# First attention of a gated Flamingo stack: the two heads of a pair on 64 rows each instead of masked queries on 128 rows

## The chip, the cores and the metric

One core of a Trainium2 chip runs the whole network as one program. The metric is the device time of one execution in microseconds (us); lower is better. Several executions of each kernel are taken and their median is compared.

## The reference, cut to what matters

The network has four layers. Each adds to `x` (8 batches, 112 tokens, 256 features) a gated cross attention and a gated feed-forward part. The change is in the cross attention of layer 0 alone: 16 heads of 64, queries from `x`, keys and values from a context of 375 tokens and one extra ("null") key and value. Queries and keys are divided by their length over the 64 features of a head, and the scores are scaled by 8:

```python
q = l2_normalize(q) * q_scale              # 8 x 16 heads x 112 x 64
k = l2_normalize(k) * k_scale              # 8 x 16 heads x 376 x 64
scores = einsum('bhqd,bhkd->bhqk', q, k) * 8.0
out = softmax(scores) @ v                  # then the output projection and a layer norm
```

All of it is in float32. The other three attentions and the self-attention in layer 0's feed-forward part have heads of 16.

## The kernel before

`network` (L1788) calls one stage after another; each is a block that all engines enter and leave together. `attention` (L248) is written for all five attentions; the first call has `kind == "cosine"`, tag `a0`, 16 heads (`H`), 8 batches (`B`).

**Layout.** With heads of 64, two heads share the 128 partitions: head 2i has its 64 features on partitions 0 to 63, head 2i+1 on 64 to 127. `kT` (keys, 128 x 8 pairs x 376) and the normalised queries come out of transposes in this form. `qm` (L405) holds the queries once per head: in `qm[:, k, :]` the 64 rows of the other head are zero, so a matmul over all 128 rows (L642) gives the scores of head k alone. The zeros come from the multiplication with `head_mask` (L833), 128 x 2, which is 8 times the product of the two gains on the head's own rows and zero on the others (`null_row`, L1026; `mask2`, L1943).

**Order of the work.** All four compute engines walk the same slots: for batch n, slot k = 0 to 15 (`slot`, L654 for TensorE, L754 for ScalarE, L912 for VectorE). TensorE issues in slot k:

1. the scores of head k into PSUM bank k % 4 (`scores`, L623); before head a it waits until the exponential of head a - 4 has been made, since that one read the same bank;
2. a first "piece" of the projections of batch n + 1 or of the end of batch n - 1 (L658);
3. the three transposes of the probabilities of head k - 4 (`transposes`, L595, matmuls at L601). They go through one PSUM bank only (`PT_BANKS` is `(4,)`), so they wait until VectorE has copied the last head's transposes out (L599);
4. a second piece (L664);
5. in odd slots the outputs of heads k - 7 and k - 6 (`outputs`, L605, matmuls at L618). The two heads are written to partitions 0 to 63 and 64 to 127 of one bank and so use 64 columns of the array each.

VectorE takes in each odd slot the maximum over the scores of the pair (L917), evicts its pieces, and copies the transposed probabilities (L902); ScalarE makes the exponentials one slot behind (L734) and evicts the other pieces.

**The pieces** of one batch (L286 to L300): c0, c1 (context transposes, slot 1), q0, q1 (slot 2), k0 to k5 (slots 3 to 6), v0 to v5 (slots 7 to 10), a0, a1 (query transposes, slots 10 and 11, evicted by L833 into `qm`), t0 to t7 (key transposes, slots 11 to 15). R0, R1 and O (reciprocal sums and output projection of the batch before) stand in slots 4, 6 and 7. Each q, k or v piece is two float32 matmuls of 512 columns, each a or t piece is four or three short transposes. Slot 0 has no piece. The last batch has only R0, R1 and O. There are two PSUM banks for pieces, in turn. The pieces of batch 0 are made ahead of the loop (L647).

A float32 matmul appears in the trace as two records, each with its own weight load (LDWEIGHTS), so one head's scores are two MATMUL records of 376 columns. The lines that matter:

```python
# scores, L634 to L645
if not (isinstance(a, int) and a < 4):
    pe.wait_ge(probs_ready, a - 3)
...
    last = nc.tensor.matmul(ps[0:TQ, k % 4, 0:nk], qm[p][:, k, :], kT[p][:, k // per_half, :], start=True, stop=True)
...
last.then_inc(scores_ready, 1)
# outputs, L615 to L620
for t, (at, kt) in enumerate(tiles):
    for j in range(per_set):
        h = s * per_set + j
        last = nc.tensor.matmul(ps[j * width:j * width + hd, OUT_BANK, (s % 4) * TQ:(s % 4 + 1) * TQ],
                                v[p][0:kt, t, h * hd:(h + 1) * hd], probsT[0:kt, h % 8, t * TQ:(t + 1) * TQ],
```

Of the kernel before, what the change touches and what calls it, by code (L numbers as in the profile page):

```python
# [19 lines left out]
ALU = mybir.AluOpType  # L20
# [3 lines left out]
B, TQ, D = 8, 112, 256  # L24
N = B * TQ
P = 128
KD = D // P
CK, KT = 375, 125
H = 16
# [218 lines left out]
def attention(nc, core, tag, kind, A, x, gate, xn, xnT, before, out=None, trickle=None):  # L248
# [14 lines left out]
    ps, ident = core["ps"], core["ident"]  # L263
# [63 lines left out]
    with ExitStack() as c:  # L327
        def sb(name, shape):
            return c.enter_context(nc.sbuf_tensor(f"{tag}_{name}", shape, FP32))
# [9 lines left out]
        else:  # L339
# [2 lines left out]
            rows = A["wo"].rearrange("(s j r) n -> j r s n", j=per_set, r=hd)  # L342
            for j in range(per_set):
                loads.append((wo[j * width:j * width + hd, :, :], rows[j]))
        mask = sb("mask", [P, per_half])
        loads.append((mask[:], A["mask"]))
        if not raw:
            wq, wk, wv = sb("wq", [P, KD, inner]), sb("wk", [P, KD, inner]), sb("wv", [P, KD, inner])
# [21 lines left out]
        if cosine:  # L370
            qk_gain = sb("qk_gain", [P, 2])
            loads += [(qk_gain[:, 0:1], A["q_scale"]), (qk_gain[:, 1:2], A["k_scale"])]
            ctx_gain, ctx_offset = sb("ctx_gain", [P, KD]), sb("ctx_offset", [P, KD])
            loads += [(ctx_gain[:], A["ctx_gain"]), (ctx_offset[:], A["ctx_offset"])]
            head_mask = sb("head_mask", [P, per_half])
            cmv, crs = sb("cmv", [KT, 3 * B, 2]), sb("crs", [KT, 3 * B])

            ss, norm, inv_norm = sb("ss", [KT, 4 * H]), sb("norm", [KT, 4 * H]), sb("inv_norm", [KT, 4 * H])
            zero.append(ss[:])
# [18 lines left out]
        if split:  # L398
            fp32r = lambda n, shape: c.enter_context(nc.sbuf_tensor(f"{tag}_{n}", shape, FP32R))
            k_high, k_low = [[fp32r(f"k_{part}{p}", [P, KD, wide]) for p in range(2)] for part in ("high", "low")]  # L400
            qm_high, qm_low = [[fp32r(f"qm_{part}{p}", [P, H, TQ]) for p in range(2)] for part in ("high", "low")]
            q_high, q_low = fp32r("q_high", [P, KD, TQ]), fp32r("q_low", [P, KD, TQ])
            q_full = q_rot if rope else sb("q_full", [P, KD, TQ])
        else:
            qm = [sb(f"qm{p}", [P, H, TQ]) for p in range(2)]  # L405
        probs = sb("probs", [TQ, 4, nk])
        probsT = sb("probsT", [KT + 1, 8, NT * TQ])
        nmax, sums, inv = sb("nmax", [TQ, 2, H]), sb("sums", [TQ, 2, H]), sb("inv", [TQ, H])
# [109 lines left out]
        def _(pe):  # L518
# [104 lines left out]
            def scores(n, k, p):  # L623
                a = H * n + k
                if k == 0:
                    if Q:
                        for b in range(PBS):
                            pe.wait_ge(piece_read[b], before_timeline(n, in_bank(b)) + 1)
                    if raw:
                        pe.wait_ge(ctx_ready[p], 8 * n + (8 if p else 16))  # L630
                    if split:
                        pe.wait_ge(qm_ready, 2 * n + 2)
                        pe.wait_ge(low_ready, 4 * n + 4)
                if not (isinstance(a, int) and a < 4):  # L634
                    pe.wait_ge(probs_ready, a - 3)
                if split:
                    q, keys = (qm_high[p][:, k, :], qm_low[p][:, k, :]), (k_high[p][:, k // per_half, :], k_low[p][:, k // per_half, :])
                    nc.tensor.matmul(ps[0:TQ, k % 4, 0:wide], q[0], keys[0], start=True, stop=False)  # L638
                    nc.tensor.matmul(ps[0:TQ, k % 4, 0:wide], q[0], keys[1], start=False, stop=False)  # L639
                    last = nc.tensor.matmul(ps[0:TQ, k % 4, 0:wide], q[1], keys[0], start=False, stop=not rope)  # L640
                else:
                    last = nc.tensor.matmul(ps[0:TQ, k % 4, 0:nk], qm[p][:, k, :], kT[p][:, k // per_half, :], start=True, stop=True)  # L642
                if rope:
                    last = nc.tensor.matmul(ps[0:TQ, k % 4, 0:nk], one_row[:], hidden[:, n, :], start=False, stop=True)
                last.then_inc(scores_ready, 1)  # L645
# [6 lines left out]
                    piece(name, 0, -1, 1)  # L652

            def slot(n, k, p, first, last):  # L654
                if k < H:
                    scores(n, k, p)
                todo = list(pieces(k, n, first, last))
                for name, m, line in todo[:1]:  # L658
                    piece(name, m, line, p)
                if k >= S_LAG or not first:  # L660
                    transposes_at = k - S_LAG
                    if transposes_at < H:
                        transposes(H * n + transposes_at, transposes_at % H)
                for name, m, line in todo[1:]:  # L664
                    piece(name, m, line, p)
                if k >= PV_LAG:
                    if k - PV_LAG < H:
                        outputs(n, k - PV_LAG, p)
                elif not first:
                    outputs(n - 1, k - PV_LAG + H, 1 - p)  # L670
# [116 lines left out]
        def _(dve):  # L787
            def piece(name, m, line, p):
# [41 lines left out]
                        nc.vector.tensor_tensor(rows, rows, bcast(inv_norm[:, i * H:(i + 1) * H], 2, hd), ALU.mult).then_inc(scaled, 1)  # L830
                elif kind == "a":
                    dve.wait_ge(piece_ready, made(name, line))
                    read(nc.vector.tensor_tensor(qm[p][:, 8 * i:8 * i + 8, :].rearrange("p (i j) q -> p i j q", j=2),  # L833
                                                 bcast(bank[:, 0:4 * TQ].rearrange("p (i q) -> p i q", q=TQ), 2, 2),
                                                 bcast(bcast(head_mask[:], 1, 4), 3, TQ), ALU.mult))
                elif kind == "q" and not rope and not cosine:
                    dve.wait_ge(piece_ready, made(name, line))
                    if split:
                        for half in range(KD):
                            last = nc.vector.tensor_scalar(q_full[:, half, :], bank[:, half * TQ:(half + 1) * TQ],  # L840
                                                           bq[:, half:half + 1], None, ALU.add)
                        read(last)
                        dve.wait_ge(piece_read[b], value)
                        split_queries(q_full[:], m, p)
                        return
                    for half in range(KD):
                        last = nc.vector.scalar_tensor_tensor(qm[p][:, half * per_half:(half + 1) * per_half, :],
                                                              bcast(bank[:, half * TQ:(half + 1) * TQ], 1, per_half), bq[:, half:half + 1],
                                                              bcast(mask[:], 2, TQ), ALU.add, ALU.mult)
                    read(last)  # L850
                elif kind == "v" and not cosine:
                    kt = tiles[i][1]
                    dve.wait_ge(piece_ready, made(name, line))
                    if i == 0 and not (isinstance(m, int) and m < 2):
                        dve.wait_ge(heads_ready, SETS * (m - 1))
                    read(nc.vector.tensor_tensor(v[p][0:kt, i, :], bank[0:kt, 0:D], bv[0:kt, :], ALU.add))
                elif kind == "r":
                    dve.wait_ge(piece_ready, made(name, line))
                    read(nc.vector.tensor_tensor(q_rot[:], bank[:, 0:KD * TQ].rearrange("p (k q) -> p k q", k=KD),
                                                 bcast(sinq[:], 1, KD), ALU.mult))  # L860
                    dve.wait_ge(piece_read[b], value)
                    dve.wait_ge(q_cos_ready, m + 1)
                    nc.vector.tensor_tensor(q_rot[:], q_rot[:], q_cos[:], ALU.add).then_inc(rot_steps, 1)
                    dve.wait_ge(rot_steps, m + 1)
                    split_queries(q_rot[:], m, p)
                elif kind == "s":
                    dve.wait_ge(piece_ready, made(name, line))
                    read(nc.vector.tensor_tensor(k_sin[:, i, :], bank[:, 0:nk], sink[:], ALU.mult))
                    dve.wait_ge(piece_read[b], value)
                    dve.wait_ge(k_cos_ready, KD * m + i + 1)  # L870
                    nc.vector.tensor_tensor(kT[p][:, i, 0:nk], kT[p][:, i, 0:nk], k_sin[:, i, :], ALU.add).then_inc(kT_ready, 1)
# [1008 lines left out]
def layouts(i):  # L1880
# [59 lines left out]
    r["same_head"] = (rows[:, None] // 64 == rows[None] // 64).astype(f32)  # L1940
    r["before"] = (np.arange(8)[None] < np.arange(8)[:, None]).astype(f32)
    own = lambda hd: (rows[:, None] // hd == np.arange(P // hd)[None]).astype(f32)
    r["mask2"], r["mask_quarter"], r["mask_one"], r["mask_eighth"] = 8 * own(64), own(16) / 4, own(16), own(16) / 8  # L1943
    r["mask2"], r["mask_quarter"], r["mask_eighth"] = [r[n].astype(f32) for n in ("mask2", "mask_quarter", "mask_eighth")]
    rot = np.zeros((P, P), f32)
    even = rows[::2]
# [21 lines left out]
```

## Time and profile before

| what | value |
|---|---|
| median of 3 runs | 2327.77 us (2325.82 to 2328.49) |
| the profiled execution, own time | 2330.31 us |
| its span, first to last instruction | 2328.5 us |
| TensorE busy | 1912.5 us (82%) |
| VectorE busy | 1402.6 us (60%) |
| ScalarE busy | 803.7 us (35%) |
| loop of the first attention, first scores to last outputs | 117 to 531 us of the span |

Engines: PE is TensorE's matmuls, PEld its weight loads, DVE VectorE, ACT ScalarE, POOL GpSimd. A row of the groups reads: line, engine, operation, what it writes <- reads, shapes, count | busy time, mean ns of one | idle time of the engine before them and who ended it. A row of the timeline reads: start, length, engine, line, operation, operands, how many merged; its length is that of the modelled ends, so the distance between two starts is the better measure of what a group costs TensorE. The windows view gives the busy time of each engine in a stretch, the granted TensorE clock (PEclk, 1.00 is 2.4 GHz) and the DMA share.

### The profile page before, as it was taken

To read this page: it belongs to the slowest core of one execution; us is meant where nothing else is said; L and a number is where in the kernel's file an instruction comes from. 1 tells how busy PE (TensorE), PEld (TensorE's weight loads), DVE (VectorE), ACT (ScalarE), POOL (GpSimd) and SP (SyncE) were. 2 spreads that over 40 slices of the span, in tenths; PEclk is the share of its full clock that TensorE was granted. 3 is DMA by queue.
4 is the path that set the end of the run, shared out by engine and by line. 5 is a ranking of instruction groups with operands and counts; after the bars stand their busy time and mean duration, and the time that the engine had idled before them with its cause. 6 is when DMAs were issued, how large, how long until landed. Compare 5 with 4: busy or idle time off the path is not lost. (4 is left out here: it accounts for less than half of the span.)

```text
span 2328.5 us, 38160 instructions
## 1 busy us (share of the span) xinstructions
PE 1912.5 (82%) x12474; PEld 1471.5 (63%) x12474; DVE 1402.6 (60%) x2736; ACT 803.7 (35%) x2173; POOL 373.5 (16%) x338
## 2 busy tenths in 40 slices
PE   0599999994884828999699999996888496699987
PEld 0255655563663526777588888885777374488874
DVE  3466666655565256887667667667777223477772
ACT  1254444441442313434234333333334132143330
POOL 0000000000000114221123223222231102322310
PEclk9999999996896868999799999997989698699995
DMA  4000000004101120000111111102321601100000
GB/s 164 29 12 8 7 7 7 0 0 138 34 0 32 60 62 19 14 13 1 51 41 36 53 37 47 43 19 70 90 67 32 211 6 44 52 15 14 7 7 18
DMA packets 73645, 91.09 MB, mean 39 GB/s; under 512 B 12242, under 2 KB 61515, under 8 KB 73292
## 3 DMA queue, kind: packets, MB, share of 16 engines
q1 hardware_dynamic: 69644, 78.84, 11.0%
q0 software_dynamic: 3904, 11.01, 1.4%
q8 instruction: 53, 0.87, 0.2%
q14 instruction: 44, 0.36, 0.1%
HBM read 81.58 MB, written 8.26 MB: 39 GB/s over the span
## 5 line engine op out<-in xcount | busy, mean ns | idle before, releaser
L734 ACT ACTIVATE a_probs<-ps,a_nmax 112x375 f32<-112x375 f32 (+1 forms) x512 | 290.7, 571 | 373.0 <-DVE a_nmax L917 361.5
L902 DVE COPY a_probsT<-ps 125x336 f32<-125x336 f32 (+1 forms) x512 | 250.2, 500 | 128.4 <-PE ps L601 128.1
L601 PEld LDWEIGHTS ps<-ident,a_probs 112*125 112x125 f32 (+1 forms) x1536 | 230.0, 190 | 100.3 <-issue 77.1
L601 PE MATMUL ps<-ident,a_probs 112*125 112x112 f32 (+1 forms) x1536 | 256.0, 277 | 37.4 <-DVE a_probsT L902 37.0
L917 DVE TENSOR_REDUCE a_nmax<-ps 112x2 f32<-112x750 f32 (+1 forms) x256 | 239.2, 935 | 35.9 <-PE ps L642 15.4
L1267 PE MATMUL ps<-e_x_high,e_w_high 128*114 128x448 f32 (+1 forms) x432 | 160.9, 373 | 23.7 <-DVE e_down_low L1392 14.1
L638 PE MATMUL ps<-a_k_high,a_qm_high 128*112 128x376 f32 x384 | 163.5, 426 | 12.3 <-POOL a_k_low L514 9.8
L1269 PE MATMUL ps<-e_x_high,e_w_low 128*114 128x448 f32 (+1 forms) x432 | 159.5, 369 | 0.0
L1268 PE MATMUL ps<-e_x_low,e_w_high 128*114 128x448 f32 (+1 forms) x432 | 159.4, 369 | 0.0
L218 PE MATMUL ps<-ident,xn 112*128 112x112 f32 x144 | 29.2, 397 | 155.4 <-DVE xn L178 143.4
L503 POOL TENSOR_TENSOR a_qm_low<-a_q_low,a_mask 128x896 fp32r<-128x896 f32 x48 | 108.2, 2274 | 261.4 <-DVE a_q_low L885 261.4
L1326 ACT ACTIVATE e_sig<-ps 114x448 f32<-114x448 f32 (+1 forms) x108 | 58.6, 543 | 217.4 <-PE ps L1269 217.4
L1366 DVE TENSOR_TENSOR e_gated<-ps,e_sig 114x448 f32<-114x448 f32 (+1 forms) x108 | 67.0, 621 | 107.6 <-ACT e_sig L1326 107.6
L639 PE MATMUL ps<-a_k_low,a_qm_high 128*112 128x376 f32 x384 | 131.8, 343 | 0.0
L640 PE MATMUL ps<-a_k_high,a_qm_low 128*112 128x376 f32 x384 | 131.3, 342 | 0.0
L618 PE MATMUL ps<-a_probsT,a_v 125*16 125x112 f32 (+2 forms) x3072 | 126.8, 266 | 3.9 <-DVE a_probsT L902 3.9
L218 PEld LDWEIGHTS ps<-ident,xn 112*128 112x128 f32 x144 | 26.1, 227 | 158.8 <-DVE xn L178 146.1
L1267 PE MATMUL ps<-e_down_high,e_h_high 114*112 114x256 f32 (+1 forms) x432 | 123.5, 286 | 0.5
L1259 POOL TENSOR_TENSOR e_w_low<-e_w_loaded,e_w_high 128x682 fp32r<-128x682 f32 x34 | 62.5, 1862 | 377.2 <-ACT e_w_high L1308 377.2
L1268 PE MATMUL ps<-e_down_low,e_h_high 114*112 114x256 f32 (+1 forms) x432 | 121.5, 281 | 0.0
L1269 PE MATMUL ps<-e_down_high,e_h_low 114*112 114x256 f32 (+1 forms) x432 | 121.1, 280 | 0.0
L618 PEld LDWEIGHTS ps<-a_probsT,a_v 125*16 125x16 f32 (+2 forms) x3072 | 87.8, 107 | 40.2 <-issue 14.3
(340 smaller groups left out, 4067.7 us busy)
## 6 DMA issues: line engine op xcount, KB each, us to landing
e_w_loaded<-in_L_ffn_W SPq DMA_DIRECT2D x36, 341.0 KB
e_up<-in_L_ffn_W SPq DMA_DIRECT2D x16, 512.0 KB, 7.4
e_down<-in_L_ffn_W SPq DMA_DIRECT2D x16, 512.0 KB, 9.1
a_cT<-in_ctxT SPq DMA_DIRECT2D x16, 375.0 KB, 3.0
e_down_loaded<-in_L_ffn_W SPq DMA_DIRECT2D x18, 228.0 KB
e_up<-in_L_ffn_w SPq DMA_DIRECT2D x8, 512.0 KB, 10.0
e_down<-in_L_ffn_w SPq DMA_DIRECT2D x8, 512.0 KB, 9.8
sorted_out<-e_rows POOLq DMA_DIRECT2D x28, 128.0 KB, 2.0
```

The costliest lines, as they stand in the source:

```text
L503: pool.tensor_tensor(qm_low[n % 2][:, heads, :], bcast(q_low[:, half, :].bitcast(FP32), 1, per_half), bcast(mask[:], 2, TQ), ALU.mult).the ...
L601: last = nc.tensor.transpose(ps[0:kt, PT_BANKS[k % PTS], t * TQ:(t + 1) * TQ], probs[:, k % 4, at:at + kt], ident[0:TQ, 0:TQ])
L618: last = nc.tensor.matmul(ps[j * width:j * width + hd, OUT_BANK, (s % 4) * TQ:(s % 4 + 1) * TQ], v[p][0:kt, t, h * hd:(h + 1) * hd], probs ...
L638: nc.tensor.matmul(ps[0:TQ, k % 4, 0:wide], q[0], keys[0], start=True, stop=False)
L639: nc.tensor.matmul(ps[0:TQ, k % 4, 0:wide], q[0], keys[1], start=False, stop=False)
L640: last = nc.tensor.matmul(ps[0:TQ, k % 4, 0:wide], q[1], keys[0], start=False, stop=not rope)
L734: nc.scalar.activation(probs[:, k % 4, :], ps[0:TQ, k % 4, 0:nk], ACT.Exp, bias=nmax[:, p, k:k + 1], accum_out=sums[:, p, k:k + 1]).then_i ...
L902: nc.vector.tensor_copy(probsT[0:rows, k % 8, :], ps[0:rows, PT_BANKS[k % PTS], 0:NT * TQ]).then_inc(pT_copied, 1)
L917: nc.vector.tensor_reduce(nmax[:, p, k - 1:k + 1], ps[0:TQ, (k - 1) % 4:(k - 1) % 4 + 2, 0:nk], AX.X, ALU.max, negate=True).then_inc(max_r ...
L1267: nc.tensor.matmul(out, left[0], right[0], start=start, stop=False)
L1268: nc.tensor.matmul(out, left[0], right[1], start=False, stop=False)
L1269: return nc.tensor.matmul(out, left[1], right[0], start=False, stop=stop)
```

## The change

For the cosine attention alone, `qm` holds each pair of queries once (8 x 112 columns instead of 16 x 112) without zeros. The scores of head k are a matmul over the head's own 64 partitions of `qm` and `kT`. Both heads of a pair are issued one after the other in the even slot, and none in the odd slot. The waits before each head and the increments of `scores_ready` after each stay. The queries are evicted by a `tensor_scalar` with one factor per partition (448 columns) in place of the masked `tensor_tensor` (896 columns). `mask2`, `mask` and `head_mask` shrink to one column.

```diff
--- before.py
+++ after.py
@@ -342,7 +342,7 @@
             rows = A["wo"].rearrange("(s j r) n -> j r s n", j=per_set, r=hd)
             for j in range(per_set):
                 loads.append((wo[j * width:j * width + hd, :, :], rows[j]))
-        mask = sb("mask", [P, per_half])
+        mask = sb("mask", [P, 1 if cosine else per_half])
         loads.append((mask[:], A["mask"]))
         if not raw:
             wq, wk, wv = sb("wq", [P, KD, inner]), sb("wk", [P, KD, inner]), sb("wv", [P, KD, inner])
@@ -372,7 +372,7 @@
             loads += [(qk_gain[:, 0:1], A["q_scale"]), (qk_gain[:, 1:2], A["k_scale"])]
             ctx_gain, ctx_offset = sb("ctx_gain", [P, KD]), sb("ctx_offset", [P, KD])
             loads += [(ctx_gain[:], A["ctx_gain"]), (ctx_offset[:], A["ctx_offset"])]
-            head_mask = sb("head_mask", [P, per_half])
+            head_mask = sb("head_mask", [P, 1])
             cmv, crs = sb("cmv", [KT, 3 * B, 2]), sb("crs", [KT, 3 * B])
 
             ss, norm, inv_norm = sb("ss", [KT, 4 * H]), sb("norm", [KT, 4 * H]), sb("inv_norm", [KT, 4 * H])
@@ -402,7 +402,7 @@
             q_high, q_low = fp32r("q_high", [P, KD, TQ]), fp32r("q_low", [P, KD, TQ])
             q_full = q_rot if rope else sb("q_full", [P, KD, TQ])
         else:
-            qm = [sb(f"qm{p}", [P, H, TQ]) for p in range(2)]
+            qm = [sb(f"qm{p}", [P, KI if cosine else H, TQ]) for p in range(2)]
         probs = sb("probs", [TQ, 4, nk])
         probsT = sb("probsT", [KT + 1, 8, NT * TQ])
         nmax, sums, inv = sb("nmax", [TQ, 2, H]), sb("sums", [TQ, 2, H]), sb("inv", [TQ, H])
@@ -639,7 +639,9 @@
                     nc.tensor.matmul(ps[0:TQ, k % 4, 0:wide], q[0], keys[1], start=False, stop=False)
                     last = nc.tensor.matmul(ps[0:TQ, k % 4, 0:wide], q[1], keys[0], start=False, stop=not rope)
                 else:
-                    last = nc.tensor.matmul(ps[0:TQ, k % 4, 0:nk], qm[p][:, k, :], kT[p][:, k // per_half, :], start=True, stop=True)
+                    rows = slice(k % 2 * hd, k % 2 * hd + hd) if cosine else slice(0, P)
+                    last = nc.tensor.matmul(ps[0:TQ, k % 4, 0:nk], qm[p][rows, k // per_half if cosine else k, :], kT[p][rows, k // per_half, :],
+                                            start=True, stop=True)
                 if rope:
                     last = nc.tensor.matmul(ps[0:TQ, k % 4, 0:nk], one_row[:], hidden[:, n, :], start=False, stop=True)
                 last.then_inc(scores_ready, 1)
@@ -652,8 +654,11 @@
                     piece(name, 0, -1, 1)
 
             def slot(n, k, p, first, last):
-                if k < H:
+                if k < H and not cosine:
                     scores(n, k, p)
+                elif k < H and k % 2 == 0:
+                    scores(n, k, p)
+                    scores(n, k + 1, p)
                 todo = list(pieces(k, n, first, last))
                 for name, m, line in todo[:1]:
                     piece(name, m, line, p)
@@ -830,9 +835,8 @@
                         nc.vector.tensor_tensor(rows, rows, bcast(inv_norm[:, i * H:(i + 1) * H], 2, hd), ALU.mult).then_inc(scaled, 1)
                 elif kind == "a":
                     dve.wait_ge(piece_ready, made(name, line))
-                    read(nc.vector.tensor_tensor(qm[p][:, 8 * i:8 * i + 8, :].rearrange("p (i j) q -> p i j q", j=2),
-                                                 bcast(bank[:, 0:4 * TQ].rearrange("p (i q) -> p i q", q=TQ), 2, 2),
-                                                 bcast(bcast(head_mask[:], 1, 4), 3, TQ), ALU.mult))
+                    read(nc.vector.tensor_scalar(qm[p][:, 4 * i:4 * i + 4, :].rearrange("p i q -> p (i q)"), bank[:, 0:4 * TQ],
+                                                 head_mask[:], None, ALU.mult))
                 elif kind == "q" and not rope and not cosine:
                     dve.wait_ge(piece_ready, made(name, line))
                     if split:
@@ -1940,7 +1944,7 @@
     r["same_head"] = (rows[:, None] // 64 == rows[None] // 64).astype(f32)
     r["before"] = (np.arange(8)[None] < np.arange(8)[:, None]).astype(f32)
     own = lambda hd: (rows[:, None] // hd == np.arange(P // hd)[None]).astype(f32)
-    r["mask2"], r["mask_quarter"], r["mask_one"], r["mask_eighth"] = 8 * own(64), own(16) / 4, own(16), own(16) / 8
+    r["mask2"], r["mask_quarter"], r["mask_one"], r["mask_eighth"] = np.full((P, 1), 8.0), own(16) / 4, own(16), own(16) / 8
     r["mask2"], r["mask_quarter"], r["mask_eighth"] = [r[n].astype(f32) for n in ("mask2", "mask_quarter", "mask_eighth")]
     rot = np.zeros((P, P), f32)
     even = rows[::2]
```

## Rows read from the trace of the kernel before

**Rows 1.** The page: busy time by engine, and the granted clock in 40 slices.

```profile
PE 1912.5 (82%) x12474; PEld 1471.5 (63%) x12474; DVE 1402.6 (60%) x2736; ACT 803.7 (35%) x2173; POOL 373.5 (16%) x338
PEclk9999999996896868999799999997989698699995
```

**Rows 2.** Windows, busy by engine: a steady stretch, slots 6 and 7, the last stage.

```profile
300.00:350.00 50.00, 50.00 (x268) 30.24 (x267) 32.03 (x51) 23.59 (x54) 0.38 (x1) 1.00 0.02 8
...
296.89:306.98 10.09, 10.09 (x53) 6.52 (x51) 7.71 (x15) 6.33 (x11) 0.00 (x0) 1.00 0.00 0
...
2296.00:2304.00 8.00, 7.14 (x14) 3.79 (x15) 2.52 (x6) 0.00 (x0) 0.00 (x0) 0.50 0.01 2
```

**Rows 3.** Groups by shape, stretch 110 to 525 us.

```profile
L642 PE MATMUL ps<-a_kT,a_qm 128*112 128x376 f32 x256 | 107.2, 501 | 0.7 <-ACT a_kT L709 0.7
...
L833 DVE TENSOR_TENSOR a_qm<-ps,a_head_mask 128x896 f32<-128x896 f32 x16 | 17.2, 1081 | 2.8 <-PE ps L558 2.8
...
L796 DVE TENSOR_TENSOR a_headsT<-ps,a_heads_raw 128x448 f32<-128x448 f32 x14 | 8.8, 625 | 10.7 <-PE ps L530 10.7
```

**Rows 4.** Timeline of PE, slots 6 to 8 of an inner batch.

```profile
300.04 0.80 PE L642 MATMUL ps<-a_kT,a_qm 128*112 128x376 f32 x2
300.67 3.62 PE L536 MATMUL ps<-a_wo,a_headsT 128*112 128x256 f32 x16
...
304.43 1.89 PE L552 MATMUL ps<-a_wv,a_cT 128*125 128x512 f32 x4
306.25 0.80 PE L618 MATMUL ps<-a_probsT,a_v 125*64 125x112 f32 x12
306.98 0.89 PE L642 MATMUL ps<-a_kT,a_qm 128*112 128x376 f32 x2
307.70 1.88 PE L552 MATMUL ps<-a_wv,a_cT 128*125 128x512 f32 x4
309.42 0.47 PE L601 MATMUL ps<-ident,a_probs 112*125 112x112 f32 x3
```

**Rows 5.** Timeline of PE in the last stage, matmuls over 32 rows between others over 128.

```profile
2296.86 2.05 PE L1722 MATMUL ps<-f_wl,xnT 128*112 128x256 f32 x4 [1.24 <-DVE f_lowT L1735]
2298.84 1.19 PE L1723 MATMUL ps<-f_right,f_lowT 32*112 32x256 f32 x2
2299.95 2.05 PE L1722 MATMUL ps<-f_wl,xnT 128*112 128x256 f32 x4
```

**Rows 6.** Timeline of PE, transposes in neighbouring slots: (0, 1), (10, 11), (14, 15), last batch, tail.

```profile
276.09 0.47 PE L601 MATMUL ps<-ident,a_probs 112*125 112x112 f32 x3
...
277.35 0.54 PE L601 MATMUL ps<-ident,a_probs 112*125 112x112 f32 x3
...
484.01 0.47 PE L601 MATMUL ps<-ident,a_probs 112*125 112x112 f32 x3
...
485.72 0.48 PE L601 MATMUL ps<-ident,a_probs 112*125 112x112 f32 x3
...
492.57 0.47 PE L601 MATMUL ps<-ident,a_probs 112*125 112x112 f32 x3
...
494.15 0.47 PE L601 MATMUL ps<-ident,a_probs 112*125 112x112 f32 x3
...
499.07 0.47 PE L601 MATMUL ps<-ident,a_probs 112*125 112x112 f32 x3
...
500.23 0.54 PE L601 MATMUL ps<-ident,a_probs 112*125 112x112 f32 x3
...
526.88 0.54 PE L601 MATMUL ps<-ident,a_probs 112*125 112x112 f32 x3
528.11 0.54 PE L601 MATMUL ps<-ident,a_probs 112*125 112x112 f32 x3 [0.69 <-DVE a_probsT L902]
```

**Rows 7.** Timeline ahead of the loop, where the first queries are evicted.

```profile
110.34 2.09 DVE L833 TENSOR_TENSOR a_qm<-ps,a_head_mask 128x896 f32<-128x896 f32 x2 [2.84 <-PE ps L558]
...
112.49 0.86 PE L562 MATMUL ps<-ident,a_k_tok 125*128 125x125 f32 x6 [0.46 <-DVE a_qm L833]
```

## The prediction

> **What bounds the kernel now.** I read the page first: TensorE is busy 82% of the span and its clock is at or near full in the first quarter [rows 1]. That is a mean over eight stages, so I went to the windows of the stage that changes. Between 300 and 350 us TensorE has work in all 50.00 us at the full clock, VectorE in 32.03, ScalarE in 23.59, and DMA moves next to nothing [rows 2]. So the inner batches of this attention are bound by TensorE's stream; what is taken out of it shortens them until another wait shows. The groups give the size of the target: the scores are 256 matmul records, 128 heads with two passes each, and TensorE hardly waits before them [rows 3]. Then I used the timeline for what a group really costs, by the distance of starts. One head's scores take 0.63 us (300.04 to 300.67), so all 128 take 81 us, 3.5% of the kernel [rows 4]. Last I looked for waits that the scores now cover. The probabilities' transposes go through a single PSUM bank, and in the tail, where nothing stands between two heads' transposes, they start 1.23 us apart, with a wait of 0.69 us for VectorE's copy. In the last batch, with one head's scores between, it is still 1.16 us [rows 6]. This is the wait that will come forward when the odd slots lose their scores.
>
> **Part 1: the two heads share the array.** The trace has no pair of matmuls on different rows. Its nearest rows are the outputs, in which two heads use 64 columns each. Four passes of 512 columns take 1.72 us (307.70 to 309.42), 0.84 ns a column, so twelve passes of 112 columns would take 1.13 us one after the other. The group takes 0.73 us (306.25 to 306.98) [rows 4]. Six rounds of two at once would be 0.56 us, and the rest is the price of changing how the array is cut. In program order each head's two passes come together, so the hardware also pairs across them. I take the same for rows: the pair's four passes of 0.315 us run in two rounds, 0.63 us instead of 1.26. The bounds are no overlap (0) and full overlap (0.63 us gained a pair); I take full, since the only packed group in the trace does that.
>
> **Part 2: changing the cut of the array.** Around the outputs: the piece before them takes 1.82 us instead of 1.72, they themselves 0.17 us over the six rounds, and the scores after them 0.72 instead of 0.63 [rows 4]. That is 0.36 us for going in and out, 0.18 us a change. In the last stage a matmul over 32 rows stands among others over 128, at half the clock (0.50, so 1.2 GHz) [rows 2]: the four passes before it take 1.98 us where the column rate gives 1.72, its two take 1.11 us instead of 0.86, 0.51 us in and out or 0.26 a change [rows 5]. Before, TensorE goes columns to whole array (the scores follow the outputs directly). After, it goes columns to rows to whole array: one more change per pair. I take 0.18 us, the row at this stage's clock; the bounds are 0 and 0.26. Net gain where nothing else waits: 0.63 - 0.18 = 0.45 us a pair.
>
> **Part 3: the odd slot loses its 0.63 us of scores between two transposes.** Their distance can't fall under 1.16 to 1.23 us; I take 1.20. What is exposed depends on the pieces in between:
> - Slots 2 to 9 hold q, k and v pieces of 1.72 us each, or O: no wait. That is 4 pairs in each of batches 1 to 6, 5 in batch 0 (whose slots 0 and 1 have no transposes yet) and the pair (6, 7) of the last batch: 30 pairs x 0.45 = 13.5 us gained.
> - Slots (10, 11) have 1.71 us between transposes and (14, 15) 1.58 [rows 6]; (12, 13) lies between, 1.645. Without the scores 1.08, 1.015 and 0.95 remain, so 0.12, 0.185 and 0.25 us turn into waiting. Gains 0.33, 0.265 and 0.20, in 7 batches: 5.6 us.
> - Slots (0, 1) have 1.26 us (276.09 to 277.35) [rows 6], with 0.63 left: 0.57 exposed, so 0.12 us lost a pair, 7 pairs: 0.8 us lost.
> - The other six pairs of the last batch have no piece between: they pay the extra change and 0.04 more of floor, 0.22 us each: 1.3 us lost.
> These are all 64 pairs: 13.5 + 5.6 - 0.8 - 1.3 = 17.0 us.
>
> **Part 4: the eviction of the queries.** 896 masked columns take 1081 ns, and 448 columns from PSUM take 625 in the product at L796 [rows 3]. So 16 x 0.46 = 7.3 us of VectorE go. In the loop TensorE's stream hides them; if that cover were gone they would be worth at most the 7.3. Ahead of the loop they are on the path: key transposes wait for both (0.46 us before the one at 112.49) [rows 7]; I count 0.6 us, between 0 and 0.9. A slower form is no danger: at 1081 ns it would only give back the 0.6.
>
> **Part 5: waits and small things.** The second head's scores are now issued a slot earlier, and wait for the exponential of three heads before k rather than of four. That one follows a maximum that VectorE now can take earlier, and at least one whole slot with its outputs lies between, so I cost it at nothing. Behind that wait would stand the pieces and transposes of the slot. The maximum itself is never later. The mask's transfer carries fewer bytes and no more instructions. On no other queue is anything moved. The `head_mask` product stays one small instruction.
>
> **Sum.** 17.0 + 0.6 = 17.6 us. The profiled execution took 2330.31 us with a span of 2328.5, 2.5 us over the median of 2327.77. Against its own time this gives 2312.7, against the median **2310.2 us**, 0.76% less.
>
> **The rivals.** A measurement of this kernel can tell about 0.2%, 4.7 us, from no change.
> - *No overlap of the halves (slower).* Between the two heads stand a semaphore increment and a wait, which the outputs' group has not. If these, or both halves writing the same 112 PSUM partitions, keep the second head from starting before the first has ended, all 64 pairs lose the 0.63 us: -17.6 + 40.3 = 22.7 us slower, 2350.5. It decides as soon as under about 0.35 us of overlap is left a pair. For it: nothing in the trace shows packed rows. Against it: the outputs, packed in the other direction. Chance 0.16.
> - *Overlap in program order only.* The order is first head, pass 1 and 2, then second head. If matmuls start strictly in that order, only the first head's second pass and the second head's first can run together: three rounds, 0.315 us less gain a pair, 20.2 in all: 2.6 us slower, 2330.4. The outputs speak against it: twelve passes in that order would need seven rounds, 0.66 us, and with the 0.17 us for the change 0.83, not 0.73. Chance 0.12. The Trainium skill, "TensorE: Matmul & The Clock Gate", Part 3, on packing small matmuls, says that matmuls start and end strictly in program order and that only weight loads are pulled ahead. By that rule this rival would be the result; this case's outputs do not fit it.
> - *The gain in the long slots turns into waits for VectorE.* It is busy 7.71 of 10.09 us in slots 6 and 7 [rows 2], the densest pair; with 0.45 us less it would still have 1.9 us to spare, but its order is fixed, and an eviction that comes late stops the next piece. If it took all 13.5 us, 4.1 would remain: 2323.7. Chance 0.10.
>
> **How the numbers follow.** The forecast has 0.62: its own range is 2301 (a change of the cut that costs 0.10 us less and fewer exposed waits) to 2316 (0.26 us a change, 64 x 0.08 = 5.1 us). To hold 8 in 10 it has to take in the waits and the order rival, so the range is 2300 to 2333; the no-overlap case is left out. Faster by over 0.2%: the forecast and half of the VectorE case, 0.67. Within 0.2%: the order rival and the other half, 0.17. Slower: 0.16.
>
> **What would show it.** Right: the scores are 256 records over 64 rows whose starts fall in pairs a few ns apart; from a pair's first start to the next group 0.80 to 0.85 us after outputs; slots (2, 3) to (8, 9) 0.45 us shorter; transposes in slots (0, 1) and in the last batch about 1.20 us apart with nothing but waiting; the query eviction near 0.62 us; the clock of this stretch still 1.00; and everything behind 535 us unchanged but 17 us earlier. Wrong: pairs of 1.26 us or 0.95 us (no overlap, program order), idle TensorE before L552 pieces (VectorE late), or a lower clock.

## The result and the profile after

The changed kernel takes 2315.28 us (median of 5 runs, 2309.68 to 2316.96) against 2327.19 us before (5 runs, 2325.82 to 2328.49). The ratio is 0.9944 with a 95% interval from 0.993 to 0.9959: faster by 11.9 us or 0.56%. The forecast was 2310.2 us, 0.76% less.

The page of the changed kernel, busy time by engine and the granted clock (compare [rows 1]):

```profile
PE 1891.0 (82%) x12474; PEld 1444.7 (62%) x12474; DVE 1392.0 (60%) x2736; ACT 801.8 (35%) x2173; POOL 373.1 (16%) x338
PEclk9999999995895958999799999997989698699995
```

TensorE's busy time falls by 21.5 us, more than the 14.4 us between the two profiled executions (2330.31 and 2315.93 us), and VectorE's by 10.6. The window that answers to the steady stretch of [rows 2]:

```profile
300.00:350.00 50.00, 49.54 (x283) 27.79 (x283) 31.13 (x51) 23.93 (x59) 0.37 (x1) 1.00 0.03 8
```

TensorE is still at work nearly all the time and at the full clock, but no longer all of it: 0.46 us in 50 are waits that did not exist before. The groups by shape, which answer to [rows 3]:

```profile
L643 PE MATMUL ps<-a_kT,a_qm 64*112 64x376 f32 x256 | 57.5, 521 | 0.7 <-ACT a_kT L714 0.7
...
L838 DVE TENSOR_SCALAR a_qm<-ps,a_head_mask 128x448 f32<-128x448 f32 x16 | 10.8, 676 | 3.1 <-PE ps L558 3.1
```

The same 256 score records now read 64 rows. The mean of one is no shorter (521 ns against 501), yet together they keep TensorE busy 57.5 us instead of 107.2: they run two at a time. What a pair costs is seen in the timeline of PE; first slot 12 of a batch, then the two transposes of slots (0, 1) of the next, then its slot 2 (compare [rows 4, 6]):

```profile
263.05 0.89 PE L643 MATMUL ps<-a_kT,a_qm 64*112 64x376 f32 x4
263.87 0.54 PE L562 MATMUL ps<-ident,a_k_tok 125*128 125x125 f32 x3
...
271.47 0.57 PE L601 MATMUL ps<-ident,a_probs 112*125 112x112 f32 x3
...
272.83 0.54 PE L601 MATMUL ps<-ident,a_probs 112*125 112x112 f32 x3 [0.41 <-DVE a_probsT L906]
...
274.35 0.89 PE L643 MATMUL ps<-a_kT,a_qm 64*112 64x376 f32 x4
275.17 1.97 PE L552 MATMUL ps<-a_wq,a_xs 128*112 128x512 f32 x4
276.98 0.47 PE L601 MATMUL ps<-ident,a_probs 112*125 112x112 f32 x3
```

Four passes take 0.82 us (263.05 to 263.87), where two heads took 0.72 + 0.63 before. The piece behind them takes 1.81 us instead of 1.72. And in slots (0, 1) TensorE now stands before the second transposes, 1.36 us behind the first.

Within a pair the records start two at a time. In the stretch from 263.15 to 263.40 us there are two of the four, which started together:

```profile
263.05 0.57 PE L643 MATMUL ps<-a_kT,a_qm 64*112 64x376 f32 x2
```

The other two, which carry the increments of `scores_ready`, start 0.41 us after these.

**A measure that does not scatter.** For the experiments I use two distances of starts. The loop time runs from the first scores to the first statistic of the layer norm behind the attention: 117.03 to 536.57, 419.5 us before; 117.89 to 524.59, 406.7 us after. It comes out the same to 0.02 us when the changed kernel is profiled again (e9 below). TensorE's granted clock is 1.00 through the whole of it in all kernels but e3, e4 and e5, where it is 0.50 for a few us in batch 0; what that adds is named there. The pair length is the distance from one group of outputs (L618) to the next, two slots later. For the batch that begins in slot 8 of batch 2 (us, worked out from the starts in the timelines; the rows of the other inner batches differ by 0.1 at most):

| pair of slots | (8,9) | (10,11) | (12,13) | (14,15) | (0,1) | (2,3) | (4,5) | (6,7) | sum |
|---|---|---|---|---|---|---|---|---|---|
| before | 9.67 | 5.77 | 4.18 | 3.75 | 3.50 | 9.66 | 8.36 | 10.09 | 54.98 |
| after | 9.24 | 5.56 | 4.06 | 3.55 | 3.70 | 9.22 | 7.88 | 9.61 | 52.81 |
| e1 paired, masked | 9.67 | 6.40 | 4.54 | 4.03 | 4.13 | 9.66 | 8.35 | 10.09 | 56.88 |
| e2 rows, own slots | 10.24 | 6.12 | 4.55 | 4.22 | 3.94 | 10.22 | 8.88 | 10.60 | 58.77 |
| e3 same rows | 9.87 | 6.19 | 4.68 | 4.18 | 4.32 | 9.84 | 8.50 | 10.24 | 57.82 |
| e5 transposes first | 9.42 | 5.88 | 5.05 | 3.93 | 3.26 | 9.41 | 8.06 | 9.79 | 54.80 |
| e4 only where bare | 9.24 | 5.56 | 4.06 | 3.55 | 3.26 | 9.22 | 7.87 | 9.61 | 52.37 |
| e6 evict twice | 9.24 | 6.15 | 4.06 | 3.55 | 3.70 | 9.22 | 7.87 | 9.61 | 53.40 |

Of the 14.4 us between the profiled executions, 12.8 lie in the loop. The loop began 0.86 us later, and behind it the program gave 2.4 us more, with not one instruction changed there; that part is scatter (e9 below).

### The profile page after: what moved, and what is told of

Its sections match the earlier page's. It is cut to its first block and busy times, and to the rows that moved or that the text cites. A ratio compares the mean times of both kernels' runs of the same rounds, so it can differ in the third digit from the quotient of the medians.

```text
span 2314.1 us, 38160 instructions
## 1 busy us (share of the span) xinstructions
PE 1891.0 (82%) x12474; PEld 1444.7 (62%) x12474; DVE 1392.0 (60%) x2736; ACT 801.8 (35%) x2173; POOL 373.1 (16%) x338
## 5 line engine op out<-in xcount | busy, mean ns | idle before, releaser
L618 PE MATMUL ps<-a_probsT,a_v 125*16 125x112 f32 (+2 forms) x3072 | 127.1, 267 | 3.9 <-DVE a_probsT L906 3.9
L618 PEld LDWEIGHTS ps<-a_probsT,a_v 125*16 125x16 f32 (+2 forms) x3072 | 88.1, 108 | 40.3 <-issue 23.5
```

## The experiments

Each kernel is timed beside the kernel before; the ratio is to that.

### e1: the pairing without the rows

```diff
--- before
-                if k < H:
+                if k < H and not cosine:
                     scores(n, k, p)
+                elif k < H and k % 2 == 0:
+                    scores(n, k, p)
+                    scores(n, k + 1, p)
```

> The pairing alone: the kernel before, with both heads of a pair issued in the even slot, but masked queries over 128 rows as before. Loop of the first attention (first scores to the layer norm behind it): 419.5 us before, 406.7 after. Theory (the gain comes only from two heads running at once on half the rows; emptying the odd slots costs waits for the single bank of transposes): nothing is gained and the waits are paid in full, from the pair lengths of the changed kernel 0.64 us in slots (0, 1), about 0.28 in each of the three short pairs, 0.6 in the pairs of the last batch, 1.5 in batch 0: loop 434 to 437 us, whole 2342 to 2346. Rival (the earlier issue brings part of the gain by itself): loop under 419.5, whole under 2327.

Measured: 2345.41 us, ratio 1.0072 (1.0046 to 1.0098), loop 437.3 us (118.29 to 555.60), just over the expected 434 to 437. The timeline of PE, slots (0, 1):

```profile
281.80 1.52 PE L642 MATMUL ps<-a_kT,a_qm 128*112 128x376 f32 x4
283.16 0.47 PE L601 MATMUL ps<-ident,a_probs 112*125 112x112 f32 x3
283.46 0.49 PE L541 MATMUL ps<-ident,a_cn 125*128 125x125 f32 x3
284.42 0.54 PE L601 MATMUL ps<-ident,a_probs 112*125 112x112 f32 x3 [0.47 <-DVE a_probsT L905]
```

The pairs with long pieces are as long as before to 0.01 us, and (0, 1) is 0.63 us longer, exactly one head's scores: in the odd slot these had cost nothing, they stood in the shade of the wait for the transposes' bank. So the pairing gives nothing by itself and costs 17.8 us of loop. In (10, 11) the loss is 0.63 as well, more than I had expected.

### e2: the rows without the pairing

```diff
--- after
-                if k < H and not cosine:
-                    scores(n, k, p)
-                elif k < H and k % 2 == 0:
-                    scores(n, k, p)
-                    scores(n, k + 1, p)
+                if k < H:
+                    scores(n, k, p)
```

> The row split alone: queries without mask, each head on its own 64 rows, but one head per slot as before, so no two of them can run at once. Theory: each head still takes two passes of 0.315 us, and there are three more changes of the array's cut per pair than before, 0.18 us each: 64 x 0.54 = 34.6 us less some 2 us that fall into waits of the last batch; loop 450 to 454 us, whole 2358 to 2363. Rival (64 rows are cheaper by themselves, or a change of the cut costs nothing): loop 419 or less.

Measured: 2356.66 us, ratio 1.0119 (1.0088 to 1.0151), loop 447.4 us (118.35 to 565.74), a little under the expected 450. The timeline of PE, slots 2 and 3:

```profile
291.02 0.88 PE L643 MATMUL ps<-a_kT,a_qm 64*112 64x376 f32 x2
291.84 1.97 PE L552 MATMUL ps<-a_wq,a_xs 128*112 128x512 f32 x4
293.64 0.47 PE L601 MATMUL ps<-ident,a_probs 112*125 112x112 f32 x3
...
295.76 0.88 PE L643 MATMUL ps<-a_kT,a_qm 64*112 64x376 f32 x2
296.57 1.98 PE L552 MATMUL ps<-a_wk,a_cT 128*125 128x512 f32 x4
```

One head alone on its 64 rows takes 0.82 us, as long as two together, and slots (2, 3) are 0.56 us longer than before for three more changes of the cut: 0.19 us each. The whole time, from two runs, is a little under the expected 2358 to 2363 as well. Half the rows save nothing; only the second head beside the first does.

### e3: both heads on the same 64 rows

```diff
--- after
-                    rows = slice(k % 2 * hd, k % 2 * hd + hd) if cosine else slice(0, P)
+                    rows = slice(0, hd) if cosine else slice(0, P)
```

> The changed kernel, but both heads of a pair use rows 0 to 63 (the odd heads' scores are then those of the even ones: that part of the computation is changed). Same instructions, sizes and cut; only the two heads can't run at once. Theory: the pair takes 0.82 + 0.63 = 1.45 us instead of 0.82, 64 times: 40 us more, loop 445 to 448, whole 2353 to 2357. Rival (the pairs are short because of smaller operands or fewer weights, not because of the two halves at once): loop near 407.

Measured: 2360.39 us, ratio 1.0135 (1.0092 to 1.0179), loop 448.9 us (118.30 to 567.20). The timeline of PE:

```profile
292.57 1.51 PE L643 MATMUL ps<-a_kT,a_qm 64*112 64x376 f32 x4
294.02 1.97 PE L552 MATMUL ps<-a_wq,a_xs 128*112 128x512 f32 x4
```

1.45 us for the pair instead of 0.82, and in the table 0.62 to 0.63 us more in every pair: two passes of 0.315 us. Nothing but the place of the second head in the array (and so the rows that it reads) differs, so the overlap of the two halves is complete and worth 0.63 us a pair. This loop is 1 us over the expected range, and the whole time, from two runs, 3 us. The excess in the loop is no part of the overlap: from the first scores to the first outputs it takes 28.7 us against 23.4 of the changed kernel, 5.2 more where four pairs at 0.63 are 2.5, and the granted clock (the third number from the end) was at half there:

```profile
122.00:124.00 2.00, 2.00 (x5) 0.60 (x3) 0.00 (x0) 1.78 (x4) 0.00 (x0) 0.50 0.00 0
```

Without these 2.7 us, an estimate of what the clock cost, the loop would be 446.2 us, in the range.

### e5: the transposes first in every even slot

```diff
--- after
+                early = cosine and k % 2 == 0 and (k < H and (k >= S_LAG or not first))
+                if early:
+                    transposes(H * n + k - S_LAG, (k - S_LAG) % H)
                 if k < H and not cosine:
...
-                if k >= S_LAG or not first:
+                if (k >= S_LAG or not first) and not early:
```

> The changed kernel with the transposes of every even slot ahead of the pair of scores, so that the scores cover the wait for the bank of the transposes again; price: one more change of the cut per pair, since the outputs are then followed by the whole array, then rows. Theory: (0, 1) pairs 0.6 us shorter, six pairs of the last batch 0.6 to 0.7 shorter, the pairs of slots 2 to 9 0.18 longer; short pairs 0.1 us shorter if they wait for the transposes' bank, 0.18 longer if they wait for evictions of pieces: loop 400 to 405, whole 2309 to 2314. Rival (a change costs nothing when the neighbours are transposes): pairs of slots 2 to 9 as in the changed kernel, loop 396 or less.

Measured: 2331.22 us, ratio 1.0019 (1.0008 to 1.0031), loop 423.1 us (117.48 to 540.60). Expected was 400 to 405: a clear miss. Two of its parts held: (0, 1) is 0.44 to 0.56 us shorter in the inner batches, and the four long pairs are 0.18 or 0.19 us longer, the price of one change once more. The short pairs are what failed, with (12, 13) a full 1.0 us longer. The timeline of PE there:

```profile
326.05 0.54 PE L601 MATMUL ps<-ident,a_probs 112*125 112x112 f32 x3 [0.45 <-DVE a_probsT L909]
326.51 0.89 PE L643 MATMUL ps<-a_kT,a_qm 64*112 64x376 f32 x4
327.33 0.86 PE L562 MATMUL ps<-ident,a_k_tok 125*128 125x125 f32 x6
328.45 0.54 PE L562 MATMUL ps<-ident,a_k_tok 125*128 125x125 f32 x3 [0.25 <-ACT a_kT L717]
328.82 0.47 PE L601 MATMUL ps<-ident,a_probs 112*125 112x112 f32 x3
```

Three key transposes now stand side by side, with two banks between them, and the third starts 1.12 us after the first: it waits for ScalarE to evict that one. In the changed kernel the third starts 1.11 us after the first too (316.68 to 317.80 us of its span), but there the transposes of the probabilities stand between them, work that now comes on top. The transposes ahead of the scores wait for VectorE's copy too (0.45 us). So the short pairs wait at both places, for the evictions of the pieces and for the copies, and both want TensorE's other work spread between them. The part on the last batch failed as well: the pairs there are 0.34 to 0.73 us shorter, but (4, 5) is 1.33 and (6, 7) 0.53 us longer. Another 3.0 us of the loss are in (8, 9) of batch 0, where TensorE stands in a second wait for VectorE's copy (1.72 us) and the clock fell (next experiment).

### e4: the transposes first only where nothing covers them

```diff
--- after
+                early = cosine and k % 2 == 0 and ((k == 0 and not first) or (last and k < H and k != 6))
```

(the rest as in e5)

> The changed kernel with the transposes ahead of the scores only where nothing else covers them: slot 0, and the last batch but for slot 6. Theory: 7 x 0.6 in slots (0, 1) and 6 x 0.6 to 0.7 in the last batch: loop 398 to 400 us, whole 2307 us (7 to 9 less than the changed kernel). Rival (the wait is VectorE's own work, not a chain through one bank, so covering it moves it): loop 404 or more.

Measured: 2310.51 us, ratio 0.9927 (0.9907 to 0.9946), loop 404.2 us (118.61 to 522.78): 2.5 us under the changed kernel, less than hoped, and by the number alone the case of the rival (404 or more). The pairs say otherwise. The timeline of PE, slots (0, 1) of an inner batch:

```profile
271.91 0.57 PE L601 MATMUL ps<-ident,a_probs 112*125 112x112 f32 x3
272.40 0.89 PE L643 MATMUL ps<-a_kT,a_qm 64*112 64x376 f32 x4
273.22 0.54 PE L541 MATMUL ps<-ident,a_cn 125*128 125x125 f32 x3
273.65 0.54 PE L601 MATMUL ps<-ident,a_probs 112*125 112x112 f32 x3
```

No wait is left before the second transposes, and the pair is 0.44 to 0.56 us shorter: the cause of the loss in (0, 1) is shown. In the last batch the pairs with nothing between fall from 3.27 to 2.93 (two of them to 2.58 and 2.57). Two things took half of it back, and the pair of outputs behind the last scores comes 0.36 us later. The first is the pair (4, 5) of the last batch, 5.18 us instead of 3.84. The timeline of all engines there:

```profile
488.14 0.89 PE L643 MATMUL ps<-a_kT,a_qm 64*112 64x376 f32 x4
...
488.96 0.60 PE L530 MATMUL ps<-ident,a_inv_wide 112*128 112x112 f32 x4
489.60 0.62 DVE L804 TENSOR_TENSOR a_headsT<-ps,a_heads_raw 128x448 f32<-128x448 f32 x1 [2.08 <-PE ps L530]
490.14 0.50 DVE L909 COPY a_probsT<-ps 126x336 f32<-126x336 f32 x1
...
490.78 0.54 PE L601 MATMUL ps<-ident,a_probs 112*125 112x112 f32 x3 [1.22 <-DVE a_probsT L909]
```

VectorE evicts R0 before it copies the transposes, and on TensorE R0 had slipped behind the transposes and the scores. VectorE stood idle 2.08 us for R0 with the copy queued behind that wait. The second is in batch 0. Timeline of PE, then windows, in which the last numbers are clock, DMA share and GB/s:

```profile
141.57 0.54 PE L601 MATMUL ps<-ident,a_probs 112*125 112x112 f32 x3 [1.27 <-DVE a_probsT L909]
...
142.77 1.81 PE L643 MATMUL ps<-a_kT,a_qm 64*112 64x376 f32 x4
144.50 3.27 PE L552 MATMUL ps<-a_wv,a_cT 128*125 128x512 f32 x4
```

```profile
142.00:144.00 2.00, 2.00 (x18) 1.12 (x16) 1.97 (x4) 1.99 (x5) 0.00 (x0) 0.93 0.00 0
144.00:146.00 2.00, 2.00 (x3) 0.82 (x3) 1.54 (x2) 0.32 (x2) 0.00 (x0) 0.50 0.00 0
```

After TensorE had stood idle 1.27 us, and then had paused within the pair of scores, its granted clock fell from 1.00 to 0.50, 1.2 GHz, and a v piece took 3.11 us instead of 1.82. Slots (8, 9) took 11.45 us instead of the 9.80 of the changed kernel, whose program is the same up to there and whose clock stayed at 1.00 through the same wait, in both profiles of it. In e1, e3 and e6 it stayed there as well through a wait of 1.27 us; in e5 it fell after waits of 1.58 and 1.72.

### e6: each query eviction made twice

```diff
--- after
+                    nc.vector.tensor_scalar(spare[p][:, 4 * i:4 * i + 4, :].rearrange("p i q -> p (i q)"), bank[:, 0:4 * TQ],
+                                            head_mask[:], None, ALU.mult)
                     read(nc.vector.tensor_scalar(qm[p][:, 4 * i:4 * i + 4, :].rearrange("p i q -> p (i q)"), bank[:, 0:4 * TQ],
                                                  head_mask[:], None, ALU.mult))
```

> The changed kernel with each query eviction made twice, the first into a spare tile: 16 x 0.68 = 10.9 us more of VectorE. Theory (the eviction's shortening was hidden inside the loop and worth only what lies ahead of it): loop unchanged within 0.5 us, 0.4 to 0.7 us more between the first query transposes and the first scores, whole within 2 us of the changed kernel. Rival (VectorE is near the bound in slots 10 to 15, so its 7 us were part of the gain): loop 3 us or more longer.

Measured: 2321.20 us, ratio 0.998 (0.9966 to 0.9994), loop 411.0 us (120.03 to 531.03), 4.3 us more: the rival. Nearly all of it is in (10, 11), 0.59 to 0.60 us in each of seven batches. From the first query transposes to the first scores it takes 0.87 us more, over the expected 0.4 to 0.7. The timeline, PE and VectorE, slots 10 and 11 (this kernel's lines stand one higher):

```profile
318.42 0.67 DVE L841 TENSOR_SCALAR a_qm<-ps,a_head_mask 128x448 f32<-128x448 f32 x1
319.01 0.93 DVE L924 TENSOR_REDUCE a_nmax<-ps 112x2 f32<-112x752 f32 x1
319.22 0.53 PE L563 MATMUL ps<-ident,a_k_tok 125*128 125x125 f32 x3 [0.56 <-DVE a_qm L841]
```

The key transpose t0 takes the bank of a0 and waits for its eviction. With scores in the odd slot this wait had been all but covered: t0 started 0.43 us behind the transposes of slot 11 before the change (320.80 to 321.23 of the span), and 1.03 here. Without them the eviction's length is on the path. It also explains (10, 11) in e1, with the slow eviction: 6.40 us, against 5.56 of the changed kernel. Of the 0.84 us between them, 0.45 are the overlap less one change and the other 0.4 the shorter eviction (1.08 to 0.68 us): t0 starts 0.85 us behind the transposes in e1 and 0.44 in the changed kernel.

### e7: besides, k5 behind the transposes in batch 0

```diff
--- e4, on TensorE, ScalarE and VectorE alike
+                cut = 0 if cosine and first and k == 6 else 1
-                for name, m, line in todo[:1]:
+                for name, m, line in todo[:cut]:
...
-                for name, m, line in todo[1:]:
+                for name, m, line in todo[cut:]:
```

The reason is in the profile of the changed kernel. Its timeline, all engines, slots 6 to 8 of batch 0:

```profile
137.70 1.89 PE L552 MATMUL ps<-a_wv,a_cT 128*125 128x512 f32 x4
138.21 1.86 DVE L821 TENSOR_REDUCE a_ss<-a_sq 125x8 f32<-125x512 f32 x3
...
140.21 0.50 DVE L906 COPY a_probsT<-ps 126x336 f32<-126x336 f32 x1
...
140.60 1.28 ACT L739 ACT_TABLE_LOAD   x1
...
140.86 0.54 PE L601 MATMUL ps<-ident,a_probs 112*125 112x112 f32 x3 [1.26 <-DVE a_probsT L906]
141.32 0.80 PE L618 MATMUL ps<-a_probsT,a_v 125*64 125x112 f32 x12
...
141.90 0.57 ACT L739 ACTIVATE a_probs<-ps,a_nmax 112x376 f32<-112x376 f32 x1
142.05 1.45 PE L643 MATMUL ps<-a_kT,a_qm 64*112 64x376 f32 x4
```

VectorE makes the three long sums of k5 before it copies the transposes; the wait was 0.64 us before the change and is 1.26 after it. And the pair of scores at 142.05 takes 1.38 us to the next group instead of 0.82. Its second head waits for the exponential at 141.90, which ScalarE made only after the square root and after an `ACT_TABLE_LOAD` of 1.28 us that came between the two.

> As the one before, and in batch 0 the piece k5 stands behind the transposes of its slot on all three engines, so that VectorE copies the transposes before the three long sums of k5, and ScalarE makes its exponential before the square root. Theory: the wait of 1.26 us for VectorE in slot 7 and the 0.56 us of the second head in slot 8 go: 1.3 to 1.9 us less than the one before, loop 396 to 398, whole 2305. Rival (they come back one slot later at the scaling of the queries): no difference.

Measured: 2308.25 us, ratio 0.9921 (0.9907 to 0.9935), loop 401.1 us (117.68 to 518.79), over the expected 396 to 398, which had counted on a shorter e4. It is 3.1 less than e4, of which 1.6 are the clock that did not fall here. First scores to first outputs takes 21.9 us instead of 23.4. Slots (8, 9) stay at 9.86: the second head no longer waits, but another wait for VectorE's copy (0.39 us) came in its place. So the first half of the theory held and the second half went as the rival said.

### e8: as e7, with the scores first again in slot 4 of the last batch

```diff
--- e7
-                early = cosine and k % 2 == 0 and ((k == 0 and not first) or (last and k < H and k != 6))
+                early = cosine and k % 2 == 0 and ((k == 0 and not first) or (last and k < H and k not in (4, 6)))
```

> As e7_also_batch0, but in slot 4 of the last batch the scores stand first again, ahead of R0 and the transposes. Theory (in e4 and e7 VectorE stood waiting for R0, which had slipped behind the scores, and the copy of the transposes queued behind it, 1.22 us): the pair (4, 5) of the last batch goes from 5.18 back to about 3.84 us, all others stay: loop 399.5 to 400.2 us against 401.1, whole 1 us less than e7, 2300 to 2308. Rival (the 1.3 us is the output projection waiting for the sums, whatever the order): pair (4, 5) stays at 5.1.

Measured: 2305.83 us (2299.84 to 2307.66), ratio 0.9901 (0.9883 to 0.992), loop 399.7 us (116.89 to 516.62). The pair (4, 5) of the last batch is back at 3.84 us and no other moved. This version beats both kernels: its loop is 7.0 us shorter than the changed kernel's, 19.8 shorter than before.

### e9: the changed kernel once more

> The changed kernel itself once more, beside the one before it, to see how far its whole time scatters when its loop does not. Theory: loop 406.7 us within 0.2 unless the clock falls after the wait in batch 0 (then 1.5 to 3 more, as in e4 and e5), whole 2310 to 2322 with the scatter made behind the loop. Rival (the scatter sits in the loop): loop off by several us.

Measured: 2317.42 us (2310.48 to 2318.17), ratio 0.995 (0.993 to 0.997). Its loop is 406.7 us again (117.86 to 524.58). Its span is 2316.4 us against 2314.1, with the whole difference behind the loop. The two sets of runs of the changed kernel reach from 2309.68 to 2318.17 us. So the whole time says little on a single us, and the loop's says it well.

## Why the prediction was right, and where it was off

Direction, range (2300 to 2333) and cause were right; the gain was 17.0 us forecast for the loop and 12.8 measured.

- **Part 1, the overlap: right.** e3 puts it at 0.62 to 0.63 us in every pair of the table, the full amount taken. The rival with no overlap is e3 itself (loop 448.9 us). The rival with program order is out: three rounds of 0.315 and a change would make 1.13 us a pair, the trace shows 0.82. The Trainium skill, "TensorE: Matmul & The Clock Gate", Part 3, says that matmuls start and end in program order. Read pass by pass, as this rival does, it does not fit this case's rows: the kernel calls one head's matmul after the other, but two of the four records start together and two 0.41 us later. With both heads on the same rows (e3) the second record starts 0.41 us behind the first and the third another 0.32, so the two that start together are the first passes of the two heads. Read call by call the order is kept, since one head's records start and end 0.01 us ahead of the other's. The prediction's remark that the outputs do not fit the rule holds in the same sense alone. The increments between the heads did not hinder the overlap, and neither did the wait, where what it waits for is done in time.
- **Part 2, a change of the cut: right.** 0.18 us taken, 0.19 found as the mean of three in e2 and 0.18 to 0.19 in e5. Long pairs of inner batches gained 0.43 to 0.48 us against 0.45 forecast, 0.2 us more in all.
- **Part 3, short pairs: mis-sized.** I exposed only the wait for the single bank. Gains of 0.21, 0.12 and 0.11 to 0.20 us stood against 0.33, 0.265 and 0.20: 3.5 us instead of 5.6. The odd slot's scores also covered the evictions of a and t pieces, as e6 and e5 show.
- **Slots (0, 1) and the last batch: right in kind.** 0.20 us lost a pair instead of 0.12, 0.6 us in all. The two starts of transposes lie 1.36 us apart where I took 1.20; about half of this difference is the part of the change of the cut that falls in the first transposes. The bare pairs of the last batch lost 0.15 to 0.20 (0.22 forecast). Its pair (6, 7) had been counted as a gain of 0.45 and lost 0.15, as O now waits for R1's eviction (0.49 us): 0.6 us.
- **Batch 0 and part 5: wrong.** Five pairs at 0.45 were 2.25 us; the gain was 0.85 up to the first outputs and -0.13 in (8, 9). This is the rival of VectorE's fixed order, at the one place where it applies, and the wait of the second head that I had costed at nothing (0.56 us). What the sum also missed: in batch 0 no outputs stand ahead of the scores up to slot 6, so these pairs pay for going into the 64 rows and out again where I took one change. The piece ahead of them takes 1.82 us (132.94 to 134.76) instead of 1.73 before.
- **Part 4, the eviction: wrong in its main claim.** Hidden, I wrote; e6 shows that in slots (10, 11) it is on the path at nearly its full length. That I did not miss more is luck: by the comparison with e1 about 0.4 us times 7, 2.8 us, came in from an eviction that I had counted at nothing, and without it the loop would have gained about 10 us. The eviction itself took 676 ns where I took 625. Ahead of the loop the gain was 0.50 us (first query transposes to first scores, 7.27 to 6.77), 0.6 forecast.

The sum of these is 17.0 + 0.2 - 2.1 - 0.6 - 0.6 - 1.5, and 0.4 for the bare pairs and the tail: 12.8 us.

## What to carry to other kernels

Count the work that leaves a slot twice: once as time saved, once as cover lost for every wait that it stood in front of, and look at all the queues for those waits, the evictions as well as the obvious buffer. In this kernel matmuls that use half the rows gained nothing alone; two on different halves gained all of it, less 0.19 us for each change of the cut, so group work of the same cut together. When a matmul is moved in TensorE's order, check what the other engines do between their own copies of that order: a piece that slips behind it stops everything queued behind its eviction.

## What was not expected of the hardware

- Two float32 matmuls on different halves of the rows, each in two passes and called one after the other, run fully side by side (0.82 us for four passes, 0.82 us for two), with a semaphore increment and a wait between them; the first passes of both start before the second pass of either.
- Going from the whole array to 64 rows and back costs 0.37 to 0.38 us at the full clock (e2 and e5), going to 64 columns and back 0.36 ([rows 4]): 0.18 to 0.19 us a change, if the two ways of each cost the same, which the rows don't separate. The Trainium skill, "TensorEngine Tiling (Array Packing)", section Key Properties, says that changing the tiling mode drains the TensorE; the price found here fits that, and half of it falls in the group behind (1.81 us for a piece of 1.72).
- After the same wait of 1.26 or 1.27 us in batch 0 the clock fell to 0.50 in e4 and stayed at 1.00 in two profiles of the changed kernel and in e1, e3 and e6. In e3 it fell in slot 1 already, behind a wait of 0.67 us ahead of the first scores, where the changed kernel had waited 0.66 and kept 1.00. What decides it was not tried.
